# Other PSUM banks for the first four transposed tiles, a split first load and a shorter warm-up, in a fused attention and gate kernel

## The chip, the cores and the metric

The kernel runs on the 8 cores of one Trainium2 chip. Each core has one of the eight batch elements and works alone: there is no exchange between cores. The metric is the device time in microseconds (us) of the slowest core. A time stands beside a profile of one execution: the profile's span runs from the first to the last instruction on a core, and the time of that execution is a little longer.

## The reference

For a batch element x of 2048 rows by 1024 columns (f16), with 16 heads of 64:

```python
xn = (x - mean(x)) / sqrt(var(x) + 1e-5)            # by row
q, k, v = ((xn @ wq.T + bq) / 8, xn @ wk.T + bk, xn @ wv.T + bv)
attn = softmax(q @ k.T + causal mask)               # per head, f32
s = (attn @ v) @ wo.T + bo
pooled = xn.reshape(..., 16, 64).sum(axis=-2)
g = silu(xn @ weight.T + pooled @ disha)
out = x + s * g
```

## The kernel before, in words

The rows of x are taken in 16 tiles of 128 (tt). A tile is normalised (LNS: two bn_stats and a bn_aggr on VectorE, lines 784 to 789; LNR: two small activations on ScalarE, lines 905 and 907; LNA: one tensor_scalar on VectorE, line 799) and then transposed into XG. Tiles 4 to 15 are transposed by DMA. The first four are transposed on TensorE: "T" is eight 128x128 transpositions into a PSUM bank (line 678), and ScalarE copies the bank to XG (line 920).

The projections are tiles of 8 chunks, each chunk 4 matmuls (line 721): V(tt, h) makes 512 columns of the values for one tile of rows, K(tc, p) and Q(tc, p) the keys and queries of a pair of heads for 512 rows, G(tt, h) the gate and O(tt, h) the output. They use the two banks of PSF in turn; VectorE empties a bank (lines 813, 823, 829, 843). The scores (S, line 733) have the four banks of PSS, the values times the scores (PV, lines 753 to 766) the two of PSO, and ScalarE takes the exponentials (line 929).

The order of the work is made on the host, in Python, by schedule(): a planner with fixed costs for each operation and fixed due times for the first loads. It steps a clock, hands each engine its next operation, and so writes one list (ORDER), through which each engine's program runs in order, waiting on semaphores. A list called queue holds the projection tiles to be made; fill_ready() says whether one can go next, fill() puts it, a chunk at a time.

At the start, TensorE waits for the 128x128 identity (eye) and runs WARM small matmuls on it (lines 662 to 664), which make nothing that is used. The SyncE queue issues the first loads one after the other (lines 585 to 597): x's tiles 0 and 1 in one transfer, eye, x's tiles 2 and 3, the first half of wv, bv, the first three pairs of wqk with bqk, tri and the second half of wv among them; then, by the plan, x's tiles 4 and 5 and what the gate's weights need.

In the plan before, TensorE's first tiles are T(0), T(1), V(0,0), T(2), T(3), V(1,0), K(0,0), Q(0,0), V(2,0). A T takes a bank of PSF like any tile of the projections, in turn with them, and it is not put inside another tile. VectorE's first operations are LNS 0, LNS 1, LNA 0, LNS 2, LNA 1, LNS 3, LNA 2, the eviction of V(0,0), LNA 3. K(0,0) waits for all four copies into XG (line 693), V(0,0) for the first copy and for wv (lines 687 and 690). Inside a tile, matmuls after the first chunk wait for no semaphore (the waits of lines 683 to 705 are made at chunk 0; the one of line 707 is for the last output tiles).

Of the kernel before, what the change touches and what calls it, by code (L numbers as in the profile page):

```python
# [7 lines left out]
F16 = mybir.dt.float16  # L8
# [4 lines left out]
NP = 128  # L13
# [57 lines left out]

WARM = 40
NEVER = float("inf")


def schedule():
# [7 lines left out]
    done = {("ev", -1): 0.0, ("ev", -2): 0.0, ("LNA", -1): 0.0, ("LNA", -2): 0.0, ("T-", -1): 0.0, ("T-", -2): 0.0,  # L84
            ("XL", 0): 3.9, ("XL", 1): 3.9, ("XL", 2): 5.3, ("XL", 3): 5.3, ("WV", 0): 9.0, ("WQK", 0): 11.5,
            ("WQK", 1): 14.0, ("WV", 1): 17.5, ("WQK", 2): 19.0, ("XL", 4): 20.0, ("XL", 5): 21.0, ("WL", 0): 23.0,
# [23 lines left out]
    cur, given, target = [None, 0], [0], [48.0]  # L110
    burst, silu = [], [None]
    left = {}
    gates_left = []
# [14 lines left out]
    def fill_ready():  # L128

        n = len(tiles)  # L130
        if cur[0] is not None:
            return True
        if not there(("ev", n - 2), 0.3):
            return False
        src = burst if burst and burst[0] == "now" else None
        if src:
            return len(src) > 1 and there(("WEFF", 15), 0.3)
        while queue and queue[0][0] in ("LN", "WEFF"):
            w = queue.pop(0)
            (norms if w[0] == "LN" else weff).append(w[1])  # L140
        for j in range(min(3 if s_next[0] else 8, len(queue))):
            w = queue[j]
            if w[0] in ("LN", "WEFF"):
                break
            ok = (there(("LNA", w[1]), 0.2) if w[0] == "T" else
                  there(("T", w[1]), 0.2) and there(("WV", w[2])) if w[0] == "V" else
                  there(("T", 4 * w[1] + 3), 0.2) and there(("WQK", 8 * w[1] + w[2])) if w[0] in "KQ" else
                  there(("NRM", w[1] // 4 * 8 + 7), 0.3) and there(("WO",)))
            if j == 0 and not ok and not s_next[0] and w[0] == "T" and done.get(("LNA", w[1]), NEVER) < clock[0] + 0.9:
                return False  # L150
            if ok:
                if j and w[0] != "O":
                    queue.insert(0, queue.pop(j))
                    return True
                if not j:
                    return True
        return False

    def fill():

        if cur[0] is None:
            now_burst = burst and burst[0] == "now"
            w = burst.pop(1) if now_burst else queue.pop(0)
            cur[0], cur[1] = len(tiles), 0
            tiles.append(w)
            if w[0] == "T":
                take("PE", 0.62 + change("whole"), ("tile", cur[0]), "T", cur[0], w[1])
                done["T-", w[1]] = done["tile", cur[0]]
                evictions.append(cur[0])
                given[0] += 2  # L170
                cur[0] = None
                return
# [112 lines left out]
    def vector():  # L285
# [40 lines left out]
        for tt in norms[:2]:  # L326
            if ("LNS", tt) not in done:
                if there(("XL", tt)) and there(("LNA", tt - 2)) and room(1.7):
                    take("DVE", 1.75, ("LNS", tt), "LNS", tt)
                    return  # L330
# [88 lines left out]
def build_program():  # L419
# [9 lines left out]

    x0_d = nc.dram_tensor("x0", [2, NP, 2 * E], F16, kind="ExternalInput").ap()  # L430
    bv_d = nc.dram_tensor("bv", [NP, E], F16, kind="ExternalInput").ap()
# [84 lines left out]
    BY_POOL = [24, 25, 26, 28, 29, 30]  # L516
    tile_no = {t: n for n, t in enumerate(TILES)}

    def bank_of(n):

        k = n - (len(TILES) - 8)
        if k < 0 or k >= 6:
            return n % 2
        return (n % 2) if k < 2 else 2 + (k - 2)

    with ExitStack() as ctx:
# [9 lines left out]
        s_wt = [sem(f"s_wt{i}") for i in range(2)]  # L536
        s_xf = [sem(f"s_xf{i}") for i in range(2)]
        s_x = [sem(f"s_x{i}") for i in range(2)]
# [5 lines left out]

        s_tile = sem("s_tile")
        s_ev = {k: sem(f"s_ev{k}") for k in "TVKQGO"}
# [37 lines left out]
        def sync_program(sp):  # L584
            sp.dma_start(out=xfirst[:, 0:2, :].rearrange("p a b -> p (a b)"), in_=x0_d[0]).then_inc(s_xf[0], 16)
            sp.dma_start(out=eye[:], in_=eye_d).then_inc(s_eye, 16)
            sp.dma_start(out=xfirst[:, 2:4, :].rearrange("p a b -> p (a b)"), in_=x0_d[1]).then_inc(s_xf[1], 16)
            sp.dma_start(out=wv[:, 0], in_=wv_d[0]).then_inc(s_wv[0], 16)
# [9 lines left out]
            for t in ORDER:  # L598
                if t[0] == "WQK":
                    c = t[1]  # L600

                    sp.wait_ge(s_tile, tile_no["Q", (c - 3) // 8, (c - 3) % 8] + 1)
                    sp.dma_start(out=wqk[c % 3][:], in_=wqk_d[c % 8].rearrange(
# [23 lines left out]
                elif t[0] == "WO":  # L627

                    sp.wait_ge(s_tile, tile_no["G", NTT - 1, 1] + 1)
                    sp.dma_start(out=wo[:], in_=wo_d).then_inc(s_wo, 16)  # L630
# [8 lines left out]
                elif t[0] == "XF":  # L639

                    sp.wait_ge(s_tile, tile_no["Q", 3, 7] + 1)
                    for i in range(4):
# [17 lines left out]
        def tensor_program(pe):  # L660
# [5 lines left out]
            def bank_free(n):  # L666

                if n >= 2 and bank_of(n) < 2:
                    before = n - 2 if n < len(TILES) - 2 else n - 6
# [101 lines left out]
        def vector_program(dve):  # L771

            for t in ORDER:
                if t[0] == "LNS":
                    tt = t[1]
                    if tt < 4:
                        x = xfirst[:, tt, :]
                        dve.wait_ge(s_xf[tt // 2], 16)
                    else:
# [10 lines left out]
                elif t[0] == "LNA":  # L790
# [3 lines left out]
                    if tt in (2, 3, 4):  # L794
                        dve.wait_ge(s_tile, tile_no["T", tt - 2] + 1)
                    elif tt >= 6:
                        dve.wait_ge(s_dt[tt % 2], turned_by_dma(tt - 2))
# [10 lines left out]
                elif t[0] == "EV" and t[2] == "V":  # L808
                    _, n, _, tt, h = t
                    if tt + h == 0:  # L810
                        dve.wait_ge(s_bv, 16)
                    dve.wait_ge(s_tile, n + 1)
                    dve.tensor_tensor(Vp[:, tt, 4 * h:4 * h + 4, :].rearrange("p a b -> p (a b)"), ps(n),  # L813
                                      bvb[:, h * 512:(h + 1) * 512], ALU.add).then_inc(s_ev["V"], 1)
                elif t[0] == "EV" and t[2] in "KQ":
                    _, n, kind, tc, p = t
                    if kind == "K" and tc + p == 0:
                        dve.wait_ge(s_bqk16, 16)
                        dve.tensor_copy(bqk[:], bqk16[:]).then_inc(s_cst, 1)
                        dve.wait_ge(s_cst, 1)  # L820
                    dve.wait_ge(s_tile, n + 1)
                    if kind == "K":
# [8 lines left out]
                elif t[0] == "EV" and t[2] == "O":  # L831
# [3 lines left out]
                    g = XG[:, tt, 4 * h:4 * h + 4, :].rearrange("p a b -> p (a b)")  # L835
                    dve.wait_ge(s_tile, n + 1)
                    dve.wait_ge(s_ev["G"], 2 * tt + h + 1)
# [58 lines left out]
        def scalar_program(act):  # L896
            act.preload_act_table_set(EXP_SET)
            act.wait_ge(s_cst0, 1)
            for t in ORDER:
# [12 lines left out]
                elif t[0] == "EV" and t[2] == "G":  # L912
                    _, n, _, tt, h = t
                    act.wait_ge(s_tile, n + 1)
                    g = XG[:, tt, 4 * h:4 * h + 4, :].rearrange("p a b -> p (a b)")
                    act.activation(g, ps(n), AF.Silu).then_inc(s_ev["G"], 1)  # L916
                elif t[0] == "EV" and t[2] == "T" and t[3] < 4:
                    _, n, _, tt = t
                    act.wait_ge(s_tile, n + 1)
                    act.activation(XG[:, tt + 1, :, :].rearrange("p a b -> p (a b)"), psT[n % 2],  # L920
                                   AF.Copy).then_inc(s_ev["T"], 1)
# [22 lines left out]
        def gpsimd_program(pool):  # L944
# [4 lines left out]
            for t in ORDER:  # L949
# [7 lines left out]
                elif t[0] == "XB":  # L957
# [6 lines left out]
                    if m == 26 or m == 30:  # L964

                        pool.wait_ge(s_tile, tile_no["O", 3 if m == 26 else 7, 1] + 1)
                    pool.wait_ge(s_ev["G"], 2 * tt + h + 1)
# [16 lines left out]
def make_inputs(inputs):  # L984
# [33 lines left out]
    )  # L1018
    first = x[:, :4 * NP].reshape(8, 2, 2, NP, E).transpose(0, 1, 3, 2, 4).reshape(8, 2, NP, 2 * E)
    return [dict(x=np.ascontiguousarray(x[b]), x0=np.ascontiguousarray(first[b]), **common) for b in range(8)]  # L1020
# [7 lines left out]
```

## Time and profile before

| what | us |
|---|---|
| median of the 3 runs shown (they lie from 527.01 to 546.92) | 527.8 |
| the profiled execution | 527.26 |
| its span on the slowest core (core 4) | 525.7 |
| span of the fastest core (core 3) | 521.0 |

The profile shows the slowest core, core 4. Times in its rows count from the core's first instruction; in a timeline row the first number is the start, the second the length, and in square brackets stands how long the engine sat idle before it and what ended that. The clock of TensorE is given as a share of 2.4 GHz: 1.00 is 2.4 GHz, 0.50 is 1.2 GHz.

### The profile page before, as it was taken

The page shows a single profiled execution, that of the slowest core. Times are in us where ns is not written, and L with a number is a line of the kernel's source. Part 1 is how long each engine was busy: PE and PEld are TensorE (multiplying, and loading weights), DVE is VectorE, ACT ScalarE, POOL GpSimd, SP SyncE. Part 2 cuts the span into 40 slices and gives each one's busy share as a digit, 9 for nine tenths or more (in the row PEclk, how much of TensorE's full clock was granted, in tenths as well). Part 3 has the DMA queues.
Part 4 walks back from the last instruction along what each step waited for, and adds up shares of the span by engine and source line. Part 5 has one row for each costly group of instructions (what it writes and reads, how often), then busy time and mean ns, then how long its engine had stood idle before and what let it go on. Part 6 is the DMA issues. An engine that isn't in the chain of part 4 may idle for free.

```text
span 525.7 us, 19908 instructions; the slowest of 8 cores (521.0 to 525.7 us)
## 1 busy us (share of the span) xinstructions
PE 493.1 (94%) x7816; PEld 228.1 (43%) x7816; DVE 243.9 (46%) x435; ACT 349.5 (66%) x415; POOL 117.7 (22%) x157
## 2 busy tenths in 40 slices
PE   4799999999999899999899998999997899999996
PEld 4344444443454454436344434444453344443453
DVE  5256375587631513453033333024400756866655
ACT  3256557777746748884788885687639788787840
POOL 0033342322301202210022221020200522551325
PEclk9999999999999899999899999999999999999999
DMA  7957564266221110530001132011204123233224
GB/s 219 280 138 154 123 178 127 89 128 170 84 82 33 50 42 2 129 75 4 17 27 41 43 93 71 2 42 43 79 19 166 47 99 108 75 123 102 70 74 162
DMA packets 29913, 47.49 MB, mean 90 GB/s; under 512 B 14976, under 2 KB 14976, under 8 KB 29440
## 3 DMA queue, kind: packets, MB, share of 16 engines
q1 hardware_dynamic: 29824, 46.22, 30.2%
q8 instruction: 67, 1.10, 0.9%
q14 instruction: 22, 0.18, 0.1%
HBM read 34.67 MB, written 8.39 MB: 82 GB/s over the span
## 4 chain that ended last, share of the span: by engine, by line
PE 84%; issue 5%; ACT 4%; DVE 4%; DMA 2%; SPq 0%; DVEq 0%; ACTq 0%
PE PSF L721 50%; PE PSS L733 15%; PE PSO L753 13%; PE PSO L766 5%; ACT PT L929 4%; DMA wv_sb<-wv 2%; DVE tS L870 1%; PE PSO L761 1%; PE PSS L721 1%; DVE xS L877 0%; DVE xS L879 0%; DVE xS L876 0%; DVE rS L881 0%; DVE KT L823 0%; ACT L911 0%
## 5 line engine op out<-in xcount | busy, mean ns | idle before, releaser
L929 ACT ACTIVATE PT<-PSS,neg 128x1024 f16<-128x1024 f32 (+1 forms) x320 | 297.9, 983 | 91.9 <-PE PSS L733 91.4
L956 POOL TENSOR_TENSOR PT<-PT,tri_sb 128x256 f16<-128x256 f16 x128 | 90.4, 717 | 390.1 <-ACT PT L929 386.6
L721 PE MATMUL PSF<-XG,wqk 128*32 128x512 f16 x2048 | 131.6, 382 | 0.4 <-issue 0.4
L733 PE MATMUL PSS<-QA,KT 64*128 64x512 f16 (+3 forms) x640 | 101.1, 353 | 10.9 <-ACT PT L929 9.6
L753 PE MATMUL PSO<-PT,Vp 128*32 128x512 f16 (+3 forms) x1280 | 91.4, 355 | 1.4 <-issue 0.5
L721 PEld LDWEIGHTS PSF<-XG,wqk 128*32 128x32 f16 x2048 | 55.6, 97 | 48.9 <-issue 10.6
L733 PEld LDWEIGHTS PSS<-QA,KT 64*128 64x128 f16 x640 | 30.6, 93 | 99.5 <-issue 95.9
L721 PE MATMUL PSF<-wv_sb,XG 128*32 128x512 f16 x1024 | 68.6, 385 | 3.6 <-issue 2.6
L721 PE MATMUL PSF<-wo_sb,QA 128*32 128x512 f16 x896 | 57.8, 380 | 2.6 <-DVE esb L843 1.8
L721 PE MATMUL PSF<-Weff,XG 128*32 128x512 f16 x1024 | 56.7, 379 | 2.3 <-DVE KT L823 1.5
L813 DVE TENSOR_TENSOR Vp<-PSF,bvb 128x512 f16<-128x512 f32 x32 | 21.9, 684 | 75.9 <-PE PSF L721 75.9
L753 PEld LDWEIGHTS PSO<-PT,Vp 128*32 128x32 f16 x1280 | 35.4, 95 | 45.8 <-issue 30.5
L766 PE MATMUL PSO<-PT,ones 128*32 128x512 f16 (+3 forms) x576 | 54.7, 356 | 0.0
L916 ACT ACTIVATE XG<-PSF 128x512 f16<-128x512 f32 x32 | 19.1, 597 | 46.4 <-PE PSF L721 46.4
L829 DVE TENSOR_SCALAR QA<-PSF,bqk 128x512 f16<-128x512 f32 x32 | 23.8, 743 | 54.1 <-PE PSF L721 54.1
L823 DVE TENSOR_SCALAR KT<-PSF,bqk 128x512 f16<-128x512 f32 x32 | 23.7, 740 | 46.2 <-PE PSF L721 46.2
L721 PEld LDWEIGHTS PSF<-Weff,XG 128*32 128x32 f16 x1024 | 31.2, 97 | 27.2 <-issue 4.6
L721 PEld LDWEIGHTS PSF<-wv_sb,XG 128*32 128x32 f16 x1024 | 28.6, 97 | 28.6 <-issue 9.1
L721 PEld LDWEIGHTS PSF<-wo_sb,QA 128*32 128x32 f16 x896 | 23.7, 96 | 25.4 <-issue 7.5
L870 DVE STREAM_TRANSPOSE tS<-PSO 128x512 f32<-128x512 f32 x24 | 17.1, 714 | 36.3 <-PE PSO L766 36.3
L843 DVE TENSOR_TENSOR esb<-PSF,bob 128x512 f32<-128x512 f32 x24 | 16.3, 680 | 32.8 <-PE PSF L721 32.8
L864 DVE TENSOR_TENSOR esb<-esb,xin 128x512 f32<-128x512 f32 x24 | 18.7, 780 | 4.1 <-DVE esb L860 4.1
(53 smaller groups left out, 249.1 us busy)
## 6 DMA issues: line engine op xcount, KB each, us to landing
wqk<-wqk SPq DMA_DIRECT2D x32, 512.0 KB, 3.6
xin<-x SPq DMA_DIRECT2D x24, 256.0 KB, 3.4
out<-esb SPq DMA_DIRECT2D x24, 256.0 KB, 2.3
wbuf<-wT SPq DMA_DIRECT2D x16, 256.0 KB, 3.8
wv_sb<-wv SPq DMA_DIRECT2D x2, 1024.0 KB, 12.2
wo_sb<-wo SPq DMA_DIRECT2D x1, 2048.0 KB, 9.1
out<-elast SPq DMA_DIRECT2D x8, 256.0 KB, 2.3
xfirst<-x SPq DMA_DIRECT2D x2, 512.0 KB, 5.5
```

The costliest lines, as they stand in the source:

```text
L721: ins = pe.matmul(ps(n)[c:c + 32, :], l[:, c:c + 32], r, start=ec == 0, stop=ec == ECH - 1)
L733: ins = pe.matmul(PSS[:, 2 * i + h, off:512], KT[64 * h:64 * h + 64, p, sc * NP:(sc + 1) * NP], QA[tc][64 * h:64 * h + 64, p, off:512], st ...
L753: pe.matmul(PSO[32 * j:32 * j + 32, 0, off:512], Vp[:, sc, p, c:c + 32], PT[u % 8][:, j % 2, off:512], start=sc == 0, stop=sc == 4 * tc + 3)
L766: ins = pe.matmul(PSO[32 * j:32 * j + 32, 1, off:512], ones[:], PT[u % 8][:, j % 2, off:512], start=begin, stop=end)
L813: dve.tensor_tensor(Vp[:, tt, 4 * h:4 * h + 4, :].rearrange("p a b -> p (a b)"), ps(n), bvb[:, h * 512:(h + 1) * 512], ALU.add).then_inc(s ...
L823: dve.tensor_scalar(KT[:, p, tc * 512:(tc + 1) * 512], ps(n), bqk[:, p:p + 1], None, ALU.add).then_inc(s_ev["K"], 1)
L829: dve.tensor_scalar(QA[tc][:, p, :], ps(n), bqk[:, 8 + p:9 + p], None, ALU.add).then_inc(s_ev["Q"], 1)
L864: dve.tensor_tensor(esb[m % 4][:], esb[m % 4][:], xin[tt % 2][:, c], ALU.add).then_inc(s_add, 1)
L870: dve.transpose(tS[:], PSO[:, 1, :]).then_inc(s_turn, 1)
L916: act.activation(g, ps(n), AF.Silu).then_inc(s_ev["G"], 1)
L929: act.activation(PT[u % 8][:, :, off:512], PSS[:, 2 * t[2]:2 * t[2] + 2, off:512], AF.Exp, bias=neg2[:], scale=0.125).then_inc(s_exp, 1)
L956: pool.tensor_tensor(a, a, tri2, ALU.mult).then_inc(s_mask, 1)
```

## The change

The four T tiles go to the four banks of PSS, one each, and have a semaphore of their own (s_turned) in place of s_tile; they wait for no bank. In the planner, a T goes ahead as soon as its normalised tile is there, also between two chunks of another tile. All other tiles keep PSF's two banks in turn, counted without the T's (IN_PSF, made()). x's tiles 0 and 1 come in one transfer each, from x itself, in rows of 2 KB; tiles 2 and 3 still come together, in rows of 4 KB. SyncE's queue has one transfer more ahead of eye, tiles 2 and 3, wv and all that follows. WARM is 30 in place of 40. The planner's due times for x's tiles and its cost of an LNS are changed.

```diff
-WARM = 40
+WARM = 30
...
-            ("XL", 0): 3.9, ("XL", 1): 3.9, ("XL", 2): 5.3, ("XL", 3): 5.3, ("WV", 0): 9.0, ("WQK", 0): 11.5,
+            ("XL", 0): 4.0, ("XL", 1): 5.0, ("XL", 2): 6.0, ("XL", 3): 6.0, ("WV", 0): 9.0, ("WQK", 0): 11.5,
...
-        if not there(("ev", n - 2), 0.3):
+
+        bank = len(banked) < 2 or there(("ev", banked[-2]), 0.3)
+        if not bank and (not queue or queue[0][0] != "T"):
             return False
...
     def fill():
 
+        if queue[:1] and queue[0][0] == "T" and there(("LNA", queue[0][1]), 0.2):
+
+            w, n = queue.pop(0), len(tiles)
+            tiles.append(w)
+            take("PE", 0.62 + change("whole"), ("tile", n), "T", n, w[1])
+            done["T-", w[1]] = done["tile", n]
+            evictions.append(n)
+            given[0] += 2
+            return
...
-                    take("DVE", 1.75, ("LNS", tt), "LNS", tt)
+                    take("DVE", 1.6, ("LNS", tt), "LNS", tt)
...
+    IN_PSF = [n for n, t in enumerate(TILES) if t[0] != "T"]
+
+    def made(n):
+
+        return IN_PSF.index(n) + 1
...
-        psT = [PSF.ap().bitcast(F16)[:, i, :] for i in range(2)]
+        psT = [PSS.ap().bitcast(F16)[:, i, :] for i in range(4)]
...
-            sp.dma_start(out=xfirst[:, 0:2, :].rearrange("p a b -> p (a b)"), in_=x0_d[0]).then_inc(s_xf[0], 16)
+            sp.dma_start(out=xfirst[:, 0, :], in_=x_d[0:NP, :]).then_inc(s_xf[0], 16)
+            sp.dma_start(out=xfirst[:, 1, :], in_=x_d[NP:2 * NP, :]).then_inc(s_xf[1], 16)
             sp.dma_start(out=eye[:], in_=eye_d).then_inc(s_eye, 16)
-            sp.dma_start(out=xfirst[:, 2:4, :].rearrange("p a b -> p (a b)"), in_=x0_d[1]).then_inc(s_xf[1], 16)
+            sp.dma_start(out=xfirst[:, 2:4, :].rearrange("p a b -> p (a b)"), in_=x0_d).then_inc(s_xf[2], 16)
...
                 if t[0] == "T":
                     _, n, tt = t
                     pe.wait_ge(s_xn, tt + 1)
-                    bank_free(n)
                     for j in range(ECH):
-                        ins = pe.transpose(psT[n % 2][:, j * NP:(j + 1) * NP], normed(tt)[:, j * NP:(j + 1) * NP], eye[:])
-                    ins.then_inc(s_tile, 1)
+                        ins = pe.transpose(psT[tt][:, j * NP:(j + 1) * NP], normed(tt)[:, j * NP:(j + 1) * NP], eye[:])
+                    ins.then_inc(s_turned, 1)
...
-                    act.wait_ge(s_tile, n + 1)
-                    act.activation(XG[:, tt + 1, :, :].rearrange("p a b -> p (a b)"), psT[n % 2],
+                    act.wait_ge(s_turned, tt + 1)
+                    act.activation(XG[:, tt + 1, :, :].rearrange("p a b -> p (a b)"), psT[tt],
                                    AF.Copy).then_inc(s_ev["T"], 1)
```

## Rows read from the trace of the kernel before

**Rows 1.** Page, part 1: busy time, share and instructions of each engine.
```profile
PE 493.1 (94%) x7816; PEld 228.1 (43%) x7816; DVE 243.9 (46%) x435; ACT 349.5 (66%) x415; POOL 117.7 (22%) x157
```

**Rows 2.** Cores: span and mean granted clock.
```profile
core 3: 521.0 us, clock 1.000
core 4: 525.7 us, clock 0.990
```

**Rows 3.** Chain of core 4, its first 34 us (start, us, what).
```profile
2.45 10.16 DMA wv_sb<-wv
...
12.74 1.94 PE PSF L721 x32
...
14.77 0.06 DVE Vp L813
...
15.38 0.55 DVE xn_b L799
...
16.17 0.61 PE PSF L678 x8
16.78 5.72 PE PSF L721 x103
22.50 2.56 issue
25.06 2.74 PE PSF L721 x17
```

**Rows 4.** Timeline of TensorE on core 1, the two gaps.
```profile
20.84 0.60 PE L721 MATMUL PSF<-wv_sb,XG 128*32 128x512 f16 x7
22.63 1.47 PE L721 MATMUL PSF<-wv_sb,XG 128*32 128x512 f16 x21 [1.19 <-issue]
...
30.74 1.47 PE L721 MATMUL PSF<-wv_sb,XG 128*32 128x512 f16 x22 [0.80 <-issue]
```

**Rows 5.** Page, part 2: busy tenths of the DMA engines in 40 slices of 13.1 us.
```profile
DMA  7957564266221110530001132011204123233224
```

**Rows 6.** Timeline of core 4, from the first loads to the second transposition.
```profile
1.51 0.42 SPq L586 DMA_DIRECT2D eye_sb<-eye  x1
1.98 0.42 SPq L587 DMA_DIRECT2D xfirst<-x  x1
...
5.55 0.69 DVE L784 BATCH_NORM_STATS2 st<-xfirst 128x6 f32<-128x512 f16 x1 [5.55 <-DMA xfirst<-x]
...
5.85 4.42 PE L664 MATMUL PSS<-eye_sb 128*128 128x128 f16 x40 [5.85 <-DMA eye_sb<-eye]
...
10.07 1.06 PE L678 MATMUL PSF<-eye_sb,xn 128*128 128x128 f16 x8
...
10.58 0.52 DVE L799 TENSOR_SCALAR xn_b<-xfirst,mv,rstd 128x1024 f16<-128x1024 f16 x1
...
11.25 0.61 PE L678 MATMUL PSF<-eye_sb,xn_b 128*128 128x128 f16 x8
...
12.63 1.01 ACT L920 ACTIVATE XG<-PSF 128x1024 f16<-128x1024 f16 x1
...
12.74 1.91 PE L721 MATMUL PSF<-wv_sb,XG 128*32 128x512 f16 x32 [0.89 <-DMA wv_sb<-wv]
```

**Rows 7.** DMA issues by line: size, median us to landing.
```profile
xin<-x SPq DMA_DIRECT2D x24, 256.0 KB, 3.4
```

**Rows 8.** Timeline of TensorE on core 7.
```profile
11.05 0.61 PE L678 MATMUL PSF<-eye_sb,xn_b 128*128 128x128 f16 x8 [1.25 <-DVE xn_b L799]
12.53 3.58 PE L721 MATMUL PSF<-wv_sb,XG 128*32 128x512 f16 x32 [0.87 <-DMA wv_sb<-wv]
```

**Rows 9.** Windows of core 7; the number after the busy times is the clock.
```profile
13.00:14.00 1.00, 1.00 (x16) 0.45 (x12) 0.00 (x0) 0.20 (x1) 0.00 (x0) 0.50 1.05 343
```

**Rows 10.** Windows of core 4, then of core 3, late in the span.
```profile
250.00:275.00 25.00, 22.81 (x332) 9.14 (x327) 5.52 (x11) 19.36 (x21) 2.64 (x4) 0.93 0.07 23
...
250.00:275.00 25.00, 22.91 (x336) 9.64 (x340) 6.27 (x12) 20.93 (x23) 4.96 (x8) 1.00 0.08 23
```

More of the change, by code:

```diff
@@ L111, in schedule @@
     burst, silu = [], [None]
+    banked = []
     left = {}
@@ L128, in fill_ready @@
     def fill_ready():
-        n = len(tiles)
         if cur[0] is not None:
             return True
-        if not there(("ev", n - 2), 0.3):
+        bank = len(banked) < 2 or there(("ev", banked[-2]), 0.3)
+        if not bank and (not queue or queue[0][0] != "T"):
             return False
@@ L144, in fill_ready @@
                 break
-            ok = (there(("LNA", w[1]), 0.2) if w[0] == "T" else
+            ok = (there(("LNA", w[1]), 0.2) if w[0] == "T" else False if not bank else
                   there(("T", w[1]), 0.2) and there(("WV", w[2])) if w[0] == "V" else
@@ L165, in fill @@
             tiles.append(w)
[L166 to L172, printed above, removed]
+            banked.append(cur[0])
         n, a = cur
@@ L428, in build_program @@
     bqk_d = nc.dram_tensor("bqk", [NP, 2 * ECH], F16, kind="ExternalInput").ap()
-    x0_d = nc.dram_tensor("x0", [2, NP, 2 * E], F16, kind="ExternalInput").ap()
+    x0_d = nc.dram_tensor("x0", [NP, 2 * E], F16, kind="ExternalInput").ap()
     bv_d = nc.dram_tensor("bv", [NP, E], F16, kind="ExternalInput").ap()
@@ L517, in build_program @@
     tile_no = {t: n for n, t in enumerate(TILES)}
+    IN_PSF = [n for n, t in enumerate(TILES) if t[0] != "T"]
+    def made(n):
+        return IN_PSF.index(n) + 1
     def bank_of(n):
         k = n - (len(TILES) - 8)
+        if TILES[n][0] == "T":
+            return 2 + TILES[n][1]
         if k < 0 or k >= 6:
-            return n % 2
-        return (n % 2) if k < 2 else 2 + (k - 2)
+            return IN_PSF.index(n) % 2
+        return IN_PSF.index(n) % 2 if k < 2 else 2 + (k - 2)
     with ExitStack() as ctx:
@@ L536, in build_program @@
         s_wt = [sem(f"s_wt{i}") for i in range(2)]
-        s_xf = [sem(f"s_xf{i}") for i in range(2)]
+        s_xf = [sem(f"s_xf{i}") for i in range(3)]
         s_x = [sem(f"s_x{i}") for i in range(2)]
@@ L543, in build_program @@
         s_dt = [sem(f"s_dt{i}") for i in range(2)]
-        s_tile = sem("s_tile")
+        s_tile, s_turned = sem("s_tile"), sem("s_turned")
         s_ev = {k: sem(f"s_ev{k}") for k in "TVKQGO"}
@@ L600, in sync_program @@
                     c = t[1]
-                    sp.wait_ge(s_tile, tile_no["Q", (c - 3) // 8, (c - 3) % 8] + 1)
+                    sp.wait_ge(s_tile, made(tile_no["Q", (c - 3) // 8, (c - 3) % 8]))
                     sp.dma_start(out=wqk[c % 3][:], in_=wqk_d[c % 8].rearrange(
@@ L627, in sync_program @@
                 elif t[0] == "WO":
-                    sp.wait_ge(s_tile, tile_no["G", NTT - 1, 1] + 1)
+                    sp.wait_ge(s_tile, made(tile_no["G", NTT - 1, 1]))
                     sp.dma_start(out=wo[:], in_=wo_d).then_inc(s_wo, 16)
@@ L639, in sync_program @@
                 elif t[0] == "XF":
-                    sp.wait_ge(s_tile, tile_no["Q", 3, 7] + 1)
+                    sp.wait_ge(s_tile, made(tile_no["Q", 3, 7]))
                     for i in range(4):
@@ L666, in bank_free @@
             def bank_free(n):
-                if n >= 2 and bank_of(n) < 2:
-                    before = n - 2 if n < len(TILES) - 2 else n - 6
+                if bank_of(n) < 2 and IN_PSF.index(n) >= 2:
+                    before = IN_PSF[IN_PSF.index(n) - (2 if n < len(TILES) - 2 else 6)]
                     pe.wait_ge(s_ev[TILES[before][0]], nth[before] + 1)
@@ L777, in vector_program @@
                         x = xfirst[:, tt, :]
-                        dve.wait_ge(s_xf[tt // 2], 16)
+                        dve.wait_ge(s_xf[min(tt, 2)], 16)
                     else:
@@ L794, in vector_program @@
                     if tt in (2, 3, 4):
-                        dve.wait_ge(s_tile, tile_no["T", tt - 2] + 1)
+                        dve.wait_ge(s_turned, tt - 2 + 1)
                     elif tt >= 6:
@@ L811, in vector_program @@
                         dve.wait_ge(s_bv, 16)
-                    dve.wait_ge(s_tile, n + 1)
+                    dve.wait_ge(s_tile, made(n))
                     dve.tensor_tensor(Vp[:, tt, 4 * h:4 * h + 4, :].rearrange("p a b -> p (a b)"), ps(n),
@@ L820, in vector_program @@
                         dve.wait_ge(s_cst, 1)
-                    dve.wait_ge(s_tile, n + 1)
+                    dve.wait_ge(s_tile, made(n))
                     if kind == "K":
@@ L835, in vector_program @@
                     g = XG[:, tt, 4 * h:4 * h + 4, :].rearrange("p a b -> p (a b)")
-                    dve.wait_ge(s_tile, n + 1)
+                    dve.wait_ge(s_tile, made(n))
                     dve.wait_ge(s_ev["G"], 2 * tt + h + 1)
@@ L913, in scalar_program @@
                     _, n, _, tt, h = t
-                    act.wait_ge(s_tile, n + 1)
+                    act.wait_ge(s_tile, made(n))
                     g = XG[:, tt, 4 * h:4 * h + 4, :].rearrange("p a b -> p (a b)")
@@ L918, in scalar_program @@
                     _, n, _, tt = t
-                    act.wait_ge(s_tile, n + 1)
-                    act.activation(XG[:, tt + 1, :, :].rearrange("p a b -> p (a b)"), psT[n % 2],
+                    act.wait_ge(s_turned, tt + 1)
+                    act.activation(XG[:, tt + 1, :, :].rearrange("p a b -> p (a b)"), psT[tt],
                                    AF.Copy).then_inc(s_ev["T"], 1)
@@ L964, in gpsimd_program @@
                     if m == 26 or m == 30:
-                        pool.wait_ge(s_tile, tile_no["O", 3 if m == 26 else 7, 1] + 1)
+                        pool.wait_ge(s_tile, made(tile_no["O", 3 if m == 26 else 7, 1]))
                     pool.wait_ge(s_ev["G"], 2 * tt + h + 1)
@@ L1018, in make_inputs @@
     )
-    first = x[:, :4 * NP].reshape(8, 2, 2, NP, E).transpose(0, 1, 3, 2, 4).reshape(8, 2, NP, 2 * E)
+    first = x[:, 2 * NP:4 * NP].reshape(8, 2, NP, E).transpose(0, 2, 1, 3).reshape(8, NP, 2 * E)
     return [dict(x=np.ascontiguousarray(x[b]), x0=np.ascontiguousarray(first[b]), **common) for b in range(8)]
```

## The prediction

> **What bounds the kernel now.** I read the page's busy times first, then the cores, then the chain of waits, the timeline of the start, and windows of the clock.
>
> TensorE is busy for 94% of the span [rows 1]: what lies on its path reaches the end, what lies beside it does not. The cores do the same work, but lie 4.7 us apart, and the slowest has the lowest clock [rows 2]. So two things can move the time: TensorE's waits, and stretches that it spends at 1.2 GHz.
>
> The change edits the first 17 us. The chain there [rows 3] runs, on core 4: wv's first half is issued at 2.45 and on the chain until 12.61; V(0,0) starts at 12.74; its eviction stands on VectorE ahead of LNA 3 (15.38), which TensorE waits for with T(3) at 16.17; V(1,0), K, Q and the first seven matmuls of V(2,0) go from 16.78 in 5.72 us; then there is a gap of 2.56 us that ends at 25.06. The gap is called "issue". It lies inside a tile, behind a matmul of its second chunk, where the program has no wait. Core 1 has it behind the same seven matmuls, but 1.19 us long, and a second one at 30.74 [rows 4]. Between its two gaps lie 119 matmuls. I read both as TensorE waiting for its next block of instructions, which comes by DMA while the loads fill the DMA engines (seven and nine tenths busy in the first two slices of 13.1 us [rows 5]).
>
> **The change part by part.** The sum is made on core 4, against the profiled execution: 527.26 us, that is 525.7 of span and 1.56 around it, 0.5 under the median of 527.8.
>
> *x's split.* Before, tiles 0 and 1 land together and VectorE starts at 5.55 [rows 6]. A transfer of 256 KB elsewhere takes 3.4 us [rows 7], so tile 0 lands between 1.06 + 3.4 = 4.46 (the first issue is one step of 0.45 ahead of eye's) and, if splitting helps nothing, 5.55. I take 4.5. That moves LNS, LNA, T(0) and T(1) up to 1 us earlier, but V(0,0) still waits for wv: on core 4 the gain is nothing. It costs one more issue on SyncE's queue, which pushes eye, tiles 2 and 3, wv and everything after them by the spacing of two issues, 1.98 - 1.51 = 0.47 us [rows 6]. If the engines are full anyway, wv lands no later; if the issue sets it, 0.47. I take the middle, +0.24, since wv is on the chain. K's weights are pushed too, but K itself comes only 5 us behind wv.
>
> The Trainium skill (DMA: Bandwidth & Descriptors, section on measured bandwidth) speaks against splitting: it wants transfers gathered to 1 MiB or more. By it the full 0.47 would fall on wv, and V(1,0) would gain 0.41 in place of 0.64, with the forecast 0.1 us later; the 256 KB transfers here, 3.4 us each, neither show that nor deny it. The sum goes without it.
>
> *Warm-up.* 40 matmuls take 4.42 us, 0.11 each at 1.2 GHz [rows 6]. Ten fewer end the warm-up 1.1 us earlier, near 9.2 to 9.6; T(0), late before because of it, starts there and ends by 10.7. No gain: wv is the later one. But ten matmuls and ten weight loads leave TensorE's stream of instructions, which counts below.
>
> *The transpositions.* By the new rules of the planner, worked through, T(2) goes between the chunks of V(0,0), after about seven of the eight (its normalised tile comes there in the plan), and T(3) right behind V(0,0). In the plan wv is due at 9.0, but on the chip it comes at 12.6, so T(2), though it needs nothing of wv, still stands behind V(0,0)'s wait. What goes is the wait for LNA 3: it now comes ahead of V(0,0)'s eviction on VectorE, its turn is due after ScalarE's copy of T(1) (12.63 + 1.01 before, [rows 6], and earlier now), so near 14, and T(3) is wanted at 15.5. Nothing new queues behind it but that eviction, for which no one waits before K. From the start of V(0,0) to that of V(1,0) there were 16.78 - 12.74 = 4.04 us; now 1.94 + 2 x 0.61 = 3.16 [rows 3, 6]. Gain 0.88, with wv's 0.24 left: -0.64 at V(1,0). K needs the fourth copy: two copies of 1.01 end some 4.5 us after V(0,0)'s start, K is due at 3.16 + 1.9 = 5.1. That covers it by 0.6. The first scores come at 28 us, so PSS's banks are free.
>
> *The gap at 22.50.* The gap takes the gain over. With ten matmuls fewer, the end of the block lies ten later in V(2,0), worth 10 x 5.72 / 103 = 0.56 us [rows 3]. No row shows when the block is fetched, so I bound it. If the block comes at the same time as before, TensorE goes on at 25.06 and has 0.56 us less to do: -0.56, whatever went on ahead. If it is asked for when the block before it begins, 119 matmuls earlier, this was at V(0,0)'s end (7 of V(2,0), 64 of K and Q, 32 of V(1,0), 8 and 8 of T(3) and T(2) make 119), 1.94 after its start. Now it lies ten matmuls on, and as T(2) went inside V(0,0), it falls at T(3)'s second: 1.94 + 0.61 + 0.1 = 2.65 after V(0,0)'s start, which is 0.24 later itself. The block then comes 0.95 later: +0.95 - 0.56 = +0.39. The ends lie on both sides of nothing. I take the middle, -0.1: 527.26 - 0.1 = 527.2 us. The gap stays over 2.5 us long in both, so the slow stretch behind it stays (17 matmuls in 2.74 us on core 4, 21 in 1.47 on core 1 [rows 3, 4]).
>
> *The rest of the plan.* Banks, semaphores and counts keep their turn (four T's took an even number of turns), and behind K the plan should be what it was, some 1.2 us earlier in its own time. The cheaper LNS may move single items.
>
> **The rivals.**
>
> *Slower: V(0,0) at 1.2 GHz.* Core 7 sat idle 1.25 us ahead of T(1) and 0.87 behind it, and V(0,0) took 3.58 us, at a clock of 0.50, where core 4 took 1.91 after a wait of 0.89 [rows 6, 8, 9]. Now T(1) ends near 10.9 on core 4 and V(0,0) starts at 12.98: 2 us idle. If this is enough, V(0,0) costs 1.67 more, most of it ahead of T(3); when the block's time follows the stream, the gap's end moves by 0.95 + 1.5 - 0.56 = +1.9: 529.2. It decides from the point at which a core idles as long as core 7 did, 2.1 us around T(1). For it: the longer wait. Against it: wv came early enough on most cores, and a block that comes at a fixed time absorbs the loss.
>
> *Faster: the gap shrinks.* Asked for later, the block meets fewer transfers. If core 4's gap becomes what core 1's was, it loses 2.56 - 1.19 = 1.37 us, and the slow stretch behind it (2.74 - 1.47 = 1.27) goes too. With -0.56, that is -3.2: 524.1; with the stretch alone, 525.4. For it: core 1 had it. Against it: a block asked for later also comes later.
>
> *The gap is no fetch.* Then the change's gain goes through: 527.26 - 0.64 = 526.6. The Trainium skill (Runtime: NRT & Kernel Launch, section on instruction fetch) has the next block fetched while one runs, mostly hidden, and would have it so; the trace differs, by gaps of 2.56 and 1.19 us behind the same matmul.
>
> *Later slow stretches.* Between 250 and 275 us core 4 has a mean clock of 0.93, core 3 of 1.00 [rows 10]: 0.07 x 25 = 1.75 us. A changed plan may add or take one: 529.0 or 525.5.
>
> **How the numbers follow.** The forecast, 527.2, has 0.45, with a range of its own from 526.2 to 528.2 (its bounds and half a microsecond for the repeats). Slower by V(0,0)'s clock 0.25, around 529.2; the gap shrinking 0.2, 524.1 to 525.4; no fetch 0.05; later stretches 0.05. Two of the slow stretches on one core would make 530.9. From 524.1 to 530.7 no more than 2 in 10 is left out. A measurement of this kernel can tell about 2%, 10.5 us, from no change; no case reaches that, so within 2% has 0.97, and the rest is for a plan that turned out otherwise.
>
> **What would show it.** Right: V(0,0) again starts at wv's landing, T(3) follows it with no wait for LNA 3, V(1,0) starts some 3.2 us behind V(0,0), and the gap stands 17 matmuls into V(2,0), ending at 24.5 to 26 on core 4. The wait ahead of V(0,0) is longer, its end within half a microsecond of before. Wrong: T(2) ahead of V(0,0); V(0,0) of 3.5 us; no gap, or one behind the same seven matmuls; a changed time with the same first 30 us, which would put it on the later plan.

## The result, and the profile after

The changed kernel is faster, by some 2 to 3 us. Its runs against runs of the kernel before on the same chip have a ratio of 0.9944, 95% interval 0.9929 to 0.996; on another chip it was 0.9956 (0.9936 to 0.9977). Applied to the median of 527.8 these are 524.8 and 525.5 us. The forecast of 527.2 us and its own range (526.2 to 528.2) lie above that; the times of the rival "the gap shrinks" (524.1 to 525.4) lie where it came out. The profiled execution took 525.15 us. Disturbed executions, which both kernels have, are left out of ratios and means.

The page of after, part 1 and one group of part 5:

```profile
PE 491.9 (94%) x7806; PEld 228.1 (44%) x7806; DVE 243.2 (46%) x435; ACT 349.6 (67%) x415; POOL 116.8 (22%) x157
...
L735 PE MATMUL PSF<-wv_sb,XG 128*32 128x512 f16 x1024 | 68.7, 385 | 0.9 <-issue 0.8
```

The same group on the page of before, where the line was 721:

```profile
L721 PE MATMUL PSF<-wv_sb,XG 128*32 128x512 f16 x1024 | 68.6, 385 | 3.6 <-issue 2.6
```

The matmuls on wv take the same time, and TensorE has ten matmuls fewer in all than in [rows 1]. What is gone stands behind the second bar: 3.6 us of idle time ahead of this group became 0.9. The slowest core is now core 6; core 4, the slowest before [rows 2], is in the middle:

```profile
core 0: 519.8 us, clock 0.996
...
core 3: 521.2 us, clock 0.994
core 4: 522.5 us, clock 0.993
...
core 6: 523.6 us, clock 0.993
```

The chain of core 6, which answers to [rows 3]:

```profile
2.46 6.37 DMA xfirst<-x
...
8.98 0.69 DVE st L798
...
10.57 0.54 DVE xn_b L813
...
11.24 1.01 PE PSS L692 x8
12.25 2.64 PE PSF L735 x26
14.89 0.55 PE PSS L692 x8
15.44 0.33 PE PSF L735 x4
15.77 0.55 PE PSS L692 x8
16.32 6.83 PE PSF L735 x124
23.15 0.48 PE PSS L747 x4
...
29.63 0.78 issue
30.41 0.82 PE PSF L735 x10
```

The order is the one worked out: T(1), seven chunks of V(0,0), T(2), the last chunk, T(3) with no wait, V(1,0). But then 124 matmuls (32 of V(1,0), 64 of K and Q, 28 of V(2,0)) run through in 6.83 us. The gap inside V(2,0) is not shorter, as on core 1 before [rows 4]; it is gone, on all eight cores. Before, it lasted 0.63 to 2.56 us, 1.70 in the mean. The second gap, which only cores 1 and 5 had before, is now on six cores (here 0.78 us, ending at 30.41).

The start of the chain is another one too. It comes from x's tiles 2 and 3 (landing at 8.83), not from wv: LNS 2, which waits for them, stands on VectorE ahead of LNA 1, so T(1) is late, and V(0,0) follows it with no wait. So it is on cores 0, 2, 6 and 7; on the other four V(0,0) still waits for wv.

Starts of stages, each a mean over the eight cores of one profiled execution, read from their timelines (us; S0 is the first tile of scores, S2 the third group of them):

| kernel | V(0,0) | K(0,0) | S0 | S2 | gap in V(2,0) |
|---|---|---|---|---|---|
| before | 12.33 | 18.24 | 25.86 | 33.41 | 1.70 |
| after | 12.40 | 18.11 | 23.25 | 31.34 | 0 |

Up to K next to nothing is gained (0.13). From K to S0 it is 7.62 against 5.14: 2.48 us, of which 1.70 are the gap and the rest the slow stretch behind it. From S0 to S2 0.54 is given back; the second gap, 0.17 us in the mean before and 0.77 after, accounts for that. Of the 2.07 that are left at S2, the span keeps 1.7, as a mean over cores and runs on the second chip (523.4 before, 521.7 after); the slowest core, which is the metric, gains 2.2 there.

Core 4 of after ahead of V(0,0) in its timeline, and then in windows, for the clock (the number behind the five engines' busy times):

```profile
11.81 0.61 PE L692 MATMUL PSS<-eye_sb,xn_b 128*128 128x128 f16 x8 [1.84 <-DVE xn_b L813]
13.27 3.04 PE L735 MATMUL PSF<-wv_sb,XG 128*32 128x512 f16 x28 [0.85 <-DMA wv_sb<-wv]
```

```profile
12.00:14.00 2.00, 1.15 (x20) 0.66 (x21) 1.58 (x4) 1.39 (x3) 0.00 (x0) 0.86 1.00 326
14.00:16.00 2.00, 2.00 (x24) 0.72 (x16) 0.55 (x1) 0.02 (x1) 0.00 (x0) 0.50 1.10 370
```

TensorE stood idle for 1.84 and 0.85 us, and nearly all of V(0,0) ran at 1.2 GHz: 28 matmuls in 3.04 us. Six of the eight cores have such a V(0,0) (2.7 to 3.1 us, against 1.7 on the other two); before, only core 7 did [rows 8, 9]. They came to it in two ways. On cores 1, 4 and 7 the clock was up and fell, after 2.7 to 2.9 us of idle time around T(1). On cores 0, 2 and 6 it had not come up yet: T(1) already took 1.01 us (in the chain of core 6 above), where it takes 0.61 at the higher level, and the profile's clock has no entry there before 13.9 us, so that its windows read 1.00. What the first rival feared came about, and the time fell all the same.

### The profile page after: what moved, and what is told of

Its sections match the earlier page's. It is cut to its first block, busy times and chain, and to the rows that moved or that the text cites. A ratio compares the mean times of both kernels' runs of the same rounds, so it can differ in the third digit from the quotient of the medians.

```text
span 523.6 us, 19885 instructions; the slowest of 8 cores (519.8 to 523.6 us)
## 1 busy us (share of the span) xinstructions
PE 491.9 (94%) x7806; PEld 228.1 (44%) x7806; DVE 243.2 (46%) x435; ACT 349.6 (67%) x415; POOL 116.8 (22%) x157
## 4 chain that ended last, share of the span: by engine, by line
PE 84%; issue 5%; ACT 5%; DVE 4%; DMA 1%; POOL 0%; SPq 0%; DVEq 0%; ACTq 0%; POOLq 0%
PE PSF L735 49%; PE PSS L747 15%; PE PSO L767 13%; PE PSO L780 5%; ACT PT L943 4%; DMA xfirst<-x 1%; DVE tS L884 1%; PE PSO L775 1%; PE PSS L735 1%; PE PSS L692 0%; DVE xS L891 0%; DVE xS L893 0%; DVE xS L890 0%; DVE rS L895 0%; DVE KT L837 0%
## 5 line engine op out<-in xcount | busy, mean ns | idle before, releaser
L735 PEld LDWEIGHTS PSF<-XG,wqk 128*32 128x32 f16 x2048 | 55.6, 97 | 49.1 <-issue 10.9
L827 DVE TENSOR_TENSOR Vp<-PSF,bvb 128x512 f16<-128x512 f32 x32 | 21.9, 684 | 74.9 <-PE PSF L735 74.9
L930 ACT ACTIVATE XG<-PSF 128x512 f16<-128x512 f32 x32 | 19.1, 597 | 46.0 <-PE PSF L735 46.0
```

The costliest lines, as they stand in the source:

```text
L735: ins = pe.matmul(ps(n)[c:c + 32, :], l[:, c:c + 32], r, start=ec == 0, stop=ec == ECH - 1)
```

## The experiments

A block is the stretch of TensorE's instructions that ends at such a gap, its packet the DMA packet of instructions that is taken to bring the next one. Theories in the expectations, as far as they go by letters: A, the matmuls taken out move the block's end, and that is all; B, the split of x changes the order of the loads and brings the block earlier; C, the transpositions in other banks, or the slower V(0,0), take the gap away; D, the second half of wv holds the block's packet up; E, the block has its own time in the stream, and loads do not matter; F, the packet is let go when TensorE's queue passes T(3)'s wait for LNA 3, so it moves with the end of LNA 3; G, the packet follows the matmuls that have run.

**One part at a time.** Two kernels that add one part to before, two that take one out of the changed kernel, and one that keeps the banks alone.

`w30_before`: before, with the short warm-up.

```diff
-WARM = 40
+WARM = 30
```

> The kernel before with 30 warm-up matmuls, nothing else. Theory A (the gap inside V(2,0) is set by where the end of a block of instructions falls in TensorE's stream, so the warm-up alone decides): the gap moves from behind 7 matmuls of V(2,0) to behind 17, and falls under 0.5 us on most cores; 2 to 3 us faster than before. Theory B (x's split lets the block land sooner): still a gap of 0.6 us or more on every core, behind 17 matmuls, at most 0.6 us faster. Theory C (the transpositions in other banks, or the slower V(0,0), take the gap away): as B, no faster than 0.6 us.

Measured: ratio 0.9979 (0.9953 to 1.0006). The gap stands 17 matmuls into V(2,0), where the sum had put it. Core 4's timeline:

```profile
23.64 1.24 PE L721 MATMUL PSF<-wv_sb,XG 128*32 128x512 f16 x17
27.59 1.47 PE L721 MATMUL PSF<-wv_sb,XG 128*32 128x512 f16 x11 [2.71 <-issue]
```

Four cores have one, of 0.80 to 2.71 us, four have none; the mean over eight is 0.79. The matmuls taken out do move the block's end; alone they do not take the gap away, and the time is not told apart from that of before.

`split_before`: before, with x's first two tiles in a transfer each.

```diff
-            sp.dma_start(out=xfirst[:, 0:2, :].rearrange("p a b -> p (a b)"), in_=x0_d[0]).then_inc(s_xf[0], 16)
+            sp.dma_start(out=xfirst[:, 0, :], in_=x_d[0:NP, :]).then_inc(s_xf[0], 16)
+            sp.dma_start(out=xfirst[:, 1, :], in_=x_d[NP:2 * NP, :]).then_inc(s_xf[1], 16)
```

> The kernel before with x's first two tiles in a transfer each, nothing else; 40 warm-up matmuls. Theory A: the gap stands behind the same seven matmuls of V(2,0), 0.6 to 2.6 us long, and the time is within 0.5 us of before. Theory B: the gap falls under 0.5 us on most cores, 2 to 3 us faster. Theory C: as A.

Measured: 1.0018 (1.0004 to 1.0031). The gap stays behind the seventh matmul on every core (0.36 to 2.28 us). Core 2:

```profile
23.51 0.60 PE L722 MATMUL PSF<-wv_sb,XG 128*32 128x512 f16 x7
26.39 2.71 PE L722 MATMUL PSF<-wv_sb,XG 128*32 128x512 f16 x21 [2.28 <-issue]
```

And V(0,0) starts at 12.87 in the mean, 0.54 later, though wv lands only 0.1 later (12.29 for 12.19). On three cores, the latest, it is another wait: eye is issued one step later, T(0) stands behind the 40 warm-up matmuls, and V(0,0) waits for the first copy into XG. Core 4:

```profile
13.12 1.91 PE L722 MATMUL PSF<-wv_sb,XG 128*32 128x512 f16 x32 [1.04 <-ACT XG L921]
```

The split by itself costs something, and it does not bring the block: B falls.

`w40_after`: the changed kernel with WARM = 40 again.

> The changed kernel with 40 warm-up matmuls again. Theory A: the gap comes back, behind 8 to 9 matmuls of V(2,0), 0.5 to 2.5 us long, and the gain over before falls to 1 us or less. Theories B and C: no gap in V(2,0), 2 to 3 us faster than before as the changed kernel is.

Measured: 0.9981 (0.9965 to 0.9998). The gap is back, behind nine matmuls, 0.27 to 1.36 us, though V(0,0) is fast on seven cores. Core 0:

```profile
21.08 0.81 PE L735 MATMUL PSF<-wv_sb,XG 128*32 128x512 f16 x9
23.25 1.26 PE L735 MATMUL PSF<-wv_sb,XG 128*32 128x512 f16 x19 [1.36 <-issue]
```

So the shorter warm-up has its part in the gap: without it the block ends ten matmuls earlier in V(2,0), and TensorE reaches that end before the next one is there. That V(0,0) is fast then does not make up for it. Four cores also wait for the first copy here, as in `split_before` (V(0,0) starts at 12.77 in the mean).

`joined_after`: the changed kernel with x's tiles 0 and 1 in one transfer again (the second diff of this section, reversed).

> The changed kernel with x's first two tiles in one transfer again (30 warm-up matmuls, the other banks). Theory A: no gap in V(2,0) beyond 0.5 us, 2 to 3 us faster than before. Theory B: the gap comes back at 0.6 us or more on every core, and the gain falls to under 1 us. Theory C: as A.

Measured: 0.995 (0.9931 to 0.9969), 524.83 us; no gap in V(2,0) but 0.20 us on core 4. The split is not what took the gap away.

`banks_only`: both undone, so that of the change the banks, the places of the T's and the plan are left.

> The changed kernel with x's first two tiles in one transfer and 40 warm-up matmuls: the other banks and the new plan alone. If the three parts add up, the earlier runs say: split alone +0.8 us, 30 warm-ups alone about -1, so the banks alone about -2 us against before, with a gap behind 9 matmuls of V(2,0) of 0.3 to 1.4 us and V(0,0) at 2.4 GHz on most cores. If the gain hangs on banks and warm-up together (the gap only goes when both are there), the banks alone give less than -1.

Measured: 0.995 (0.9921 to 0.9979). A gap behind nine matmuls on six cores, 0.27 to 1.34 us, 0.55 in the mean over eight where before had 1.70. In time the banks, the T's places and the plan bring by themselves all of the gain that these runs tell apart: the ratio is that of `joined_after`, which has the short warm-up besides. So the long warm-up is seen to cost time only beside the split of x (`w40_after`), and there no run sets it against the short one on the same chip. Nine matmuls for seven: two of the twelve by which the block's end moves in the changed kernel come with the banks and the plan, ten with the warm-up.

**What the block waits for: the loads.** Each of these moves a load to a later place on SyncE's queue.

`wv1_late_before`: before, with the second half of wv behind the fifth pair of wqk (the expectations count the pairs from nought).

```diff
-                if c == 1:
-                    sp.dma_start(out=wv[:, 1], in_=wv_d[1]).then_inc(s_wv[1], 16)
...
+                    if c == 4:
+                        sp.dma_start(out=wv[:, 1], in_=wv_d[1]).then_inc(s_wv[1], 16)
```

> The kernel before, with the second half of wv (1 MB) loaded behind the fourth pair of wqk (near 30 us) in place of 6 us. Theory D (the gap is a fetch of instructions whose packet stands behind the load that its DMA engine is busy with, and around 15 to 20 us that is the second half of wv): the instruction packet starts 2 us or more earlier than K's start + 2.8, the gap behind 7 matmuls of V(2,0) falls under 0.5 us on most cores, 2 us or more faster. Theory E (the fetch has its own time in the stream, the loads do not matter): gap as before, 0.6 to 2.6 us, time within 0.7 us of before.

Measured: 1.0085 (1.0058 to 1.0112), slower. The gap stays, 1.46 to 2.55 us: D falls. The loss is a new wait on every core, here on core 2, of TensorE for keys whose eviction stands on VectorE behind a tile of x that lands late:

```profile
48.33 0.69 DVE L784 BATCH_NORM_STATS2 st<-xin 128x6 f32<-128x512 f16 x1 [5.69 <-DMA xin<-x]
...
51.01 1.05 PE L721 MATMUL PSF<-wv_sb,XG 128*32 128x512 f16 x8 [4.10 <-DVE KT L823]
```

`gate_late_before`: before, with the gate's weights (four transfers of 256 KB, 1 MB in all) moved in the same way.

```diff
+    late = [("WL", 0), ("WL", 1)]
+    ORDER = [t for t in ORDER if t not in late]
+    ORDER[ORDER.index(("WQK", 4)) + 1:ORDER.index(("WQK", 4)) + 1] = late
```

> The kernel before, with the first loads for the gate's weights (two of 256 KB for D2, two of 256 KB for wbuf) behind the fourth pair of wqk in place of 9 to 12 us. Theory D: these stand behind wv's second half, so the gap in V(2,0) stays, shorter by at most 0.5 us on average; the second gap, in V(3,0), goes on the cores that had it, as the engines are free by then; 0 to 1 us faster. Theory E: both gaps as before. A third way, in which the fetch shares the DMA engines with all queued loads alike: the first gap shrinks by 1 us or more.

Measured: 1.0081 (1.0052 to 1.011). The first gap falls from 1.70 to 0.87 in the mean, the second is gone on every core, and a wait like the one above takes the gain and more. Core 2:

```profile
46.65 1.04 PE L724 MATMUL PSF<-wv_sb,XG 128*32 128x512 f16 x8 [4.43 <-DVE KT L826]
```

`both_late_joined`: `joined_after` with both moves. It has no ratio; its profiled execution took 534.27 us.

> The changed kernel with x's first two tiles in one transfer, and both the second half of wv and the gate's first loads behind the fourth pair of wqk. Theory D: neither gap on any core, 3 to 4.5 us faster than before, so faster than the changed kernel by 1 us or more. Theory E: as the joined kernel without this (2.8 us faster than before), second gap 0 to 2 us on most cores.

Neither gap is left on any core, and the packet of the block in V(2,0) starts at 18.07 in the mean (19.57 in `joined_after`); the price is a wait of 9.70 us on core 3 ahead of 49.04. The gaps live on the loads' traffic, and E falls.

`gate_later_joined`: `joined_after` with the gate's weights behind the seventh pair (`("WQK", 6)` in the diff above), to be rid of the second gap.

> The changed kernel with x's first two tiles in one transfer, and the gate's first loads (D2 and wbuf, 1 MB) behind the sixth pair of wqk (near 45 us). If the gap in V(3,0) comes from its block standing behind these loads, it goes on all cores, S2 starts 0.5 to 1 us earlier than in the joined kernel (30.98 on average), and no wait near 46 us comes in its place, as VectorE has no tile of x to wait for there: 3 to 4 us faster than before, 1 us or more faster than the changed kernel. If the wait for K's eviction near 46 us is one for loads at any place, it comes again and the kernel is slower than before.

Measured: 0.9988 (0.9966 to 1.001). The second gap is gone, and S2 starts at 30.07 (30.98 in `joined_after`). Core 7 has the first one, of 0.93 us. And the loads, now at 42 us and after, bring a gap there: on seven cores, 0.33 to 2.16 us, 1.19 in the mean over eight. Core 1, its timeline, then windows of it (the last two numbers are the share of the DMA engines and GB/s):

```profile
49.34 0.82 PE L737 MATMUL PSF<-wv_sb,XG 128*32 128x512 f16 x10
52.32 0.61 PE L737 MATMUL PSF<-wv_sb,XG 128*32 128x512 f16 x6 [2.16 <-issue]
```

```profile
50.00:52.00 2.00, 0.16 (x2) 0.00 (x0) 0.00 (x0) 0.31 (x1) 1.29 (x2) 1.00 1.46 90
52.00:54.00 2.00, 1.68 (x34) 1.29 (x38) 0.00 (x0) 0.00 (x0) 0.00 (x0) 1.00 1.06 397
```

TensorE is at full clock, waits for nothing that the program shows, and the packets that start in the first of these windows add up to 1.46 times the engines' time. In both places where these loads stood, the block that fell due under them came late.

**What lets the packet go.** The DMA view counts instruction packets apart (q8). Cutting its window finer and finer finds when the block's packet starts. Core 4 of before, from 21.9 to 22.1 us:

```profile
q1 hardware_dynamic: 24, 0.06, 152.6%
q8 instruction: 1, 0.02, 51.2%
```

Core 6 of after, from 19.6 to 19.8:

```profile
q1 hardware_dynamic: 28, 0.06, 79.9%
q8 instruction: 1, 0.02, 29.6%
```

One packet of 0.02 MB at 22.01 and at 19.74 among a full queue of loads; from 14 (and 13) us up to there these cores had none. Core 4 of before goes on at 25.06, 3.1 us after the packet's start. Against three events of TensorE and VectorE, means over eight cores (standard deviation in brackets; V(0,0)'s 28th matmul is the last one ahead of T(2) in the changed kernel):

| kernel | packet | after V(0,0)'s 28th matmul | after T(3)'s start | after LNA 3's end |
|---|---|---|---|---|
| before | 21.11 | 6.90 (0.51) | 5.15 (0.47) | 5.40 (0.47) |
| after | 19.78 | 4.80 (0.36) | 3.95 (0.41) | 5.31 (0.69) |
| ev_first_after | 21.34 | 7.11 (0.25) | 4.81 (0.25) | 4.96 (0.25) |

In before, LNA 3, T(3) and K stand at fixed distances, and nothing tells them apart. In after, LNA 3 is done while V(0,0) still runs. From kernel to kernel the last column changes least: over the ten kernels with the loads in one of the two orders that the change compares, its means lie from 4.96 to 5.71. Core 6 of after, VectorE:

```profile
14.02 0.55 DVE L813 TENSOR_SCALAR xn_b<-xfirst,mv,rstd 128x1024 f16<-128x1024 f16 x1 [0.85 <-ACT rstd L921]
15.89 0.69 DVE L827 TENSOR_TENSOR Vp<-PSF,bvb 128x512 f16<-128x512 f32 x1 [1.32 <-PE PSF L735]
```

`ev_first_after` puts LNA 3 behind the eviction of V(0,0) again, as it was before, and changes nothing else:

```diff
+    ORDER.remove(("LNA", 3))
+    v0 = [i for i, t in enumerate(ORDER) if t[0] == "EV" and t[2:] == ("V", 0, 0)][0]
+    ORDER.insert(v0 + 1, ("LNA", 3))
```

> The changed kernel with LNA 3 behind the eviction of V(0,0) on VectorE again, nothing else. Theory F (the block's fetch is let go when TensorE's queue gets past T(3)'s wait for LNA 3; its packet starts some 5.3 us after LNA 3's end): LNA 3 ends 1 us or more later, the packet follows it (still 4.9 to 5.6 us behind on average), and a gap of 0.5 to 1.5 us comes back 19 matmuls into V(2,0), on most cores; the gain of the changed kernel falls from 2 us to 1 us or less. Theory G (the fetch follows the matmuls: the packet starts some 4 us after T(3)'s first transposition or 4.9 after V(0,0)'s end, LNA 3 has no part in it): no gap, the start 0.3 to 0.6 us later than in the changed kernel, the gain 1.5 us or more.

Measured: 0.999 (0.9969 to 1.0011): no gain that can be told from none, and 527.3 us in the mean where `after_again`, on the same chip, has 525.6. Core 6 of this kernel, VectorE and TensorE:

```profile
14.39 0.69 DVE L830 TENSOR_TENSOR Vp<-PSF,bvb 128x512 f16<-128x512 f32 x1 [1.76 <-PE PSF L738]
15.00 0.54 DVE L816 TENSOR_SCALAR xn_b<-xfirst,mv,rstd 128x1024 f16<-128x1024 f16 x1
15.69 0.61 PE L695 MATMUL PSS<-eye_sb,xn_b 128*128 128x128 f16 x8 [1.42 <-DVE xn_b L816]
...
23.04 0.82 PE L738 MATMUL PSF<-wv_sb,XG 128*32 128x512 f16 x9 [0.38 <-issue]
```

LNA 3 ends at 15.54 in place of 14.57, and although V(0,0)'s 28th matmul ended 1.5 us earlier on this core (13.39 against 14.89), the packet comes later: 20.6 in place of 19.7. Over the cores LNA 3 ends 1.92 later and the packet comes 1.56 later, while T(3)'s start moved by 0.71 and V(0,0)'s 28th matmul came 0.74 earlier. So LNA 3's place sets the packet's time here, as F has it, and G, in which LNA 3 has no part, falls. The gap is back on six cores, at 0.38 to 1.21 us, on core 6 behind nineteen matmuls (nine of them in the row above). S0 lies at 24.71 against 23.18 in `after_again` of the same chip. Of these 1.53 us, K's later start (18.80 against 17.96) makes 0.84: T(3)'s own wait; the gap makes 0.42 in the mean, and the rest is the stretch behind it. The profiled execution, at 525.76 us, is the fastest of this kernel's ten.

Core by core, LNA 3 is not the whole of it. In after its column has the largest spread of the table, since the cores with a slow V(0,0) have later packets. Core 1, TensorE, VectorE and the DMA view from 21.2 to 21.4 us:

```profile
13.06 3.10 PE L735 MATMUL PSF<-wv_sb,XG 128*32 128x512 f16 x28 [0.87 <-DMA wv_sb<-wv]
...
13.97 0.55 DVE L813 TENSOR_SCALAR xn_b<-xfirst,mv,rstd 128x1024 f16<-128x1024 f16 x1 [0.44 <-ACT rstd L921]
...
q8 instruction: 1, 0.02, 28.3%
```

Its packet starts at 21.29, 6.8 us after LNA 3's end and 5.1 after V(0,0)'s 28th matmul. On core 5, where V(0,0) is fast, it starts at 17.90, 4.6 after the one and 4.7 after the other. Counted from the later of the two, the spread falls to 0.27 in after, from 0.91 to 0.35 in `joined_after` and from 0.48 to 0.17 in `w20_joined`; in before and `ev_first_after` LNA 3 is the later one on every core. So the request seems to stand behind both, the wait for LNA 3 and the matmuls of V(0,0). That TensorE's queue runs ahead of its array, but only some way, would fit this; no row shows the queue, so it is not shown.

**Shorter still.** `w20_joined`: `joined_after` with WARM = 20.

> The joined kernel with 20 warm-up matmuls. The ends of the blocks lie ten matmuls later again. Theory F: the packet still starts 5 to 5.6 us after LNA 3, no gap in V(2,0) on any core, the gap in V(3,0) behind 28 matmuls or so and 0.5 us shorter; T(0) and T(1) at 1.2 GHz, V(0,0) at 1.2 GHz on most cores. 0 to 0.7 us faster than the joined kernel, 2.5 to 3.5 us faster than before.

Measured: 0.9963 (0.9943 to 0.9983). No gap in V(2,0), the second one on two cores only, but V(0,0) at 1.2 GHz on all eight (3.04 us in the mean), and K 1 us later. No better. `after_again` is the changed kernel once more, on that chip:

> The changed kernel itself once more, on the chip and beside the kernel before that the other three have: 1.5 to 3.5 us faster than before (0.994 to 0.997).

0.9956, as told above. No version clearly beats the changed kernel; `joined_after` is not told apart from it.

## Why the prediction was right and wrong

**The step that failed is the gap at 22.50.** I had it stay, over 2.5 us long on core 4; it is gone on all eight cores (1.70 us in the mean). I bounded it by a block that comes when it came before (-0.56) and one asked for 119 matmuls earlier, which would come 0.95 later (+0.39). Neither end let it come earlier. Its packet came 1.33 us earlier (21.11 to 19.78), and its end lay twelve matmuls further on in V(2,0), not ten: 0.67 us by the rate of the sum, 0.54 when the 0.13 by which K starts earlier is taken off. The two together, 1.87, cover the 1.70. The mistake was to tie the request to matmuls alone and to leave out LNA 3's wait: in `ev_first_after` LNA 3 moved later by itself, and the packet with it, against the matmuls. I had the mover in hand, LNA 3 ahead of the eviction, and priced it by the 0.88 us on the array alone. It ended 1.25 us earlier in the mean (15.71 to 14.46). Why the packet then starts some 5 us later stays open.

**The transpositions.** Where V(0,0) is fast the gain is as worked out: core 5 of after starts K at 16.34, 4.80 behind its V(0,0), where it was 5.70 on seven cores of before. That is 0.90 for the 0.88 of the sum. Over eight cores V(0,0)'s clock took 0.7 of it, and 0.13 was left at K.

**The rival "V(0,0) at 1.2 GHz"** came about on six cores, but its condition, 2.1 us of idle time around T(1), held on three of them (1, 4 and 7); on the other three the shorter warm-up had not brought the clock up, which I had not thought of. Its +1.9 assumed that the block follows the stream. The loss is 0.7 us in the mean (2.57 for 28 matmuls, 1.88 before; 1.69 at the higher level) and was hidden by what the transpositions gave. Its own objection, a block at a fixed time that absorbs the loss, is not borne out: the six cores with V(0,0) at 1.2 GHz reach S0 10.9 to 11.5 us after its start, cores 3 and 5 after 10.3 and 9.9. It is the second gap, longest on cores 3 and 5 (1.48 and 2.09 us), that makes up for it: they reach S2 19.4 and 19.3 us after V(0,0)'s start, the other six after 18.3 to 19.1.

**The rival "the gap shrinks"** had the size (525.4 or 524.1) by luck, for its reason was wrong: the block was not asked for later into lighter traffic, it came earlier, under full traffic.

**"The gap is no fetch"** falls by the packets: in every kernel that has the gap in V(2,0), the block's packet starts 2.3 to 3.5 us before TensorE goes on, on each core that has it. The Trainium skill (Runtime: NRT & Kernel Launch, section on instruction fetch mechanics) has blocks of 16 KiB fetched while the one before runs, and calls crossing into the next one mostly hidden. The packets of 0.02 MB agree with the block. That it is hidden agrees where fewer loads are queued, as in `both_late_joined`, which has no gap up to 36 us; with the loads in the queue the runs show gaps of 0.2 to 2.7 us.

**x's split** gives nothing, as costed. The 0.24 for wv is not seen: wv is issued 0.47 later and lands as before (12.20 for 12.19 in the mean). In the changed kernel V(0,0) starts where it did (12.40 against 12.33), on four cores now behind T(1) and x's tiles 2 and 3, where I had wv as the later one. With the long warm-up the split costs 0.54 at V(0,0)'s start, in part by the wait for the first copy.

**Warm-up**: costed at nothing but its ten matmuls of block. These move the block's end as said, and with the long warm-up the gap is back (`w40_after`). What was left out is that beside the split the long warm-up holds up the first copy on some cores. Price: V(0,0) is slow on six cores with 30 and on one with 40.

**Later plan**: unchanged in what counts, except the second gap, which I had not followed. It gives back 0.5 us: with the first gap gone, TensorE reaches the end of the next block sooner, and that one had not come either.

**A reading ahead of the sum** was wrong, and nothing was worked out from it: the slowest core did not have the lowest clock. Core 6 had 0.988, core 4 0.990.

**Left open**: why a packet needs 5 us under loads, that is, behind what it stands in the DMA engines; what the banks, the T's places and the planner's costs do one by one, apart from LNA 3's place; and a version with the loads spread thin enough to lose both gaps without a late x tile, which was not tried. That part of the gain on the slowest core which goes beyond the mean over the cores was not traced either.

## What to carry to other kernels

An "issue" gap in the middle of a tile, at the same instruction count on every core and while loads fill the DMA engines, points to a wait for instructions: look for the instruction queue's packet in the DMA view, and for the semaphore wait that holds its engine's queue up some microseconds earlier. That wait can be worth more than its idle time on the array, since letting it end sooner can bring the block earlier; taking instructions out of the stream moves the block's end further on. Here, moving heavy loads only moved the gap to where they went, or brought a longer wait for data.

## What the hardware showed that was not expected

With the DMA engines' share near 1 (0.9 to 1.2 in windows of 2 us from 12 to 22 us, core 6 of after), an instruction packet starts 5.0 to 5.4 us after the end of LNA 3 in the means of the table, 4.6 to 6.8 on the single cores of after, where a slow V(0,0) holds it up too. TensorE goes on 2.3 to 3.5 us after the packet's start. That a shorter warm-up slows V(0,0) on more cores (in the changed kernel six with 30 matmuls and one with 40; all eight with 20 in `w20_joined`) and that the kernel is faster for all that was not expected: the cores with a fast V(0,0) lose their lead again to a longer second gap.
